# Token shift by SP transfers in place of two matmuls, score pairs in a new order

**Profiler page.** How to read it: one execution, slowest core, us unless ns; L and a number is a source line. 1 busy time by engine, 2 the same in 40 slices (tenths; PEclk the granted TensorE clock), 3 DMA queues, 4 the chain that set the end, 5 groups by cost and what they waited for, 6 DMA issues and landing times.

```text
span 586.6 us, 15017 instructions
## 1 busy us (share of the span) xinstructions
PE 526.3 (90%) x5646; PEld 374.9 (64%) x5646; DVE 435.0 (74%) x1070; ACT 440.8 (75%) x1172; POOL 391.3 (67%) x239
## 2 busy tenths in 40 slices
PE   5988999999999999999999999999979997967722
PEld 4466656687567776686766657767854875644602
DVE  3777899978858666685556787667787779978687
ACT  2373868896998799789697897899687966936624
POOL 2020197997788889999799998899757454424221
PEclk9997999999999999999999999999997999997765
DMA  8900010100200030110110200030001200000000
GB/s 299 399 3 10 1 37 1 41 21 1 56 10 2 3 93 3 33 32 2 28 39 1 65 1 2 2 75 21 3 2 36 59 21 2 1 18 1 2 18 19
DMA packets 12952, 21.47 MB, mean 37 GB/s; under 512 B 1488, under 2 KB 7504, under 8 KB 12752
## 3 DMA queue, kind: packets, MB, share of 16 engines
q1 hardware_dynamic: 12448, 20.25, 11.5%
q10 hardware_dynamic: 432, 0.25, 0.2%
HBM read 12.11 MB, written 1.05 MB: 22 GB/s over the span
## 4 chain that ended last, share of the span: by engine, by line
PE 76%; ACT 12%; DVE 7%; issue 4%; DMA 1%; POOL 1%; DVEq 0%; SPq 0%; ACTq 0%
PE ps L846 8%; PE ps L707 7%; PE ps L759 6%; PE ps L940 6%; PE ps L904 6%; PE ps L774 5%; PE ps L915 5%; PE ps L886 4%; PE ps L859 4%; PE ps L893 4%; PE ps L874 4%; PE ps L947 4%; ACT probsT L1025 2%; PE ps L719 2%; PE ps L868 2%
## 5 line engine op out<-in xcount | busy, mean ns | idle before, releaser
L629 POOL TENSOR_TENSOR inv_norm<-guarded,minus_half 128x16 f32<-128x16 f32 x32 | 93.2, 2913 | 5.1 <-DVE guarded L1403 5.0
L1092 ACT ACTIVATE probs_l<-ps,neg_max_l 128x128 f32<-128x128 f32 x256 | 90.7, 389 | 2.3 <-DVE neg_max_l L1410 1.9
L633 POOL TENSOR_TENSOR rot_a<-rot_a,rot_b 128x1024 f32<-128x1024 f32 x32 | 75.6, 2362 | 0.0
L645 POOL TENSOR_TENSOR probs_l<-probs_l,row_sum_l 128x1024 f32<-128x1024 f32 x32 | 61.0, 1905 | 17.9 <-DVE row_sum_l L1418 17.8
L846 PE MATMUL ps<-w_qkv,hT_l 128*128 128x512 f32 x128 | 65.8, 608 | 0.0
L1025 ACT ACTIVATE probsT<-ps 128x512 f32<-128x512 f32 (+1 forms) x96 | 47.1, 532 | 24.2 <-PE ps L759 24.1
L638 POOL TENSOR_TENSOR rot_a<-rot_a,inv_norm 128x1024 f32<-128x1024 f32 x32 | 60.9, 1903 | 2.3
L759 PE MATMUL ps<-ident,probs 128*128 128x128 f32 x320 | 51.3, 301 | 10.2 <-ACT probs L1006 10.2
L1092 ACT ACTIVATION_READ_ACCUMULATOR probs_l<-ps,neg_max_l 128x1 f32 x256 | 58.9, 230 | 0.0
L759 PEld LDWEIGHTS ps<-ident,probs 128*128 128x128 f32 x320 | 40.9, 155 | 24.0 <-ACT probs L1006 11.7
L1006 ACT ACTIVATE probs<-probs 128x1232 f32<-128x1232 f32 x32 | 39.4, 1233 | 21.4 <-POOL probs L608 11.7
(11 more groups left out here) (162 smaller groups left out, 1283.5 us busy)
## 6 DMA issues: line engine op xcount, KB each, us to landing
v_win<-v_win SPq DMA_DIRECT2D x56, 128.0 KB, 2.3
bias_t<-score_bias SPq DMA_DIRECT2D x1, 2464.0 KB, 16.3
layer_w<-layer SPq DMA_DIRECT2D x2, 900.0 KB, 10.6
w_qkv<-wqkv SPq DMA_DIRECT2D x2, 768.0 KB, 10.0
v_flat<-value_tables SPq DMA_DIRECT2D x4, 272.0 KB, 2.8
x_res<-x SPq DMA_DIRECT2D x4, 256.0 KB, 7.5
probs_l<-rot SPq DMA_DIRECT2D x1, 768.0 KB, 7.4
out<-x_res SPq DMA_DIRECT2D x3, 256.0 KB, 2.2
```

The costliest lines, as they stand in the source:

```text
L629: g.tensor_tensor(inv_norm[:, t], guarded[:, t], minus_half, ALU.pow).then_inc(norms_inverted.sem, 1)
L633: g.tensor_tensor(rot_a[:, t], rot_a[:, t], rot_b[:, t % 2], ALU.add).then_inc(rot_added.sem, 1)
L645: g.tensor_tensor(w, w, row_sum_l[:, t].unsqueeze(2).to_broadcast([P, LH, P]), ALU.mult).then_inc(probs_ready.sem, 1)
L1092: last = a(probs_l[:, t % 2, tile(hd)], ps.bank(it, "S", t, half)[:, tile(c)], ACT.Exp, bias=neg_max_l[:, t, hd:hd + 1], accum_out=row_sum ...
```

**Timings so far.**

- profiled execution, its own time: 588.52 us
- span of its profile: 586.6 us
- TensorE busy: 526.3 us (90%)
- VectorE busy: 435.0 us (74%)
- ScalarE busy: 440.8 us (75%)
- GpSimd busy: 391.3 us (67%)
- chain that ended last: TensorE 76%, ScalarE 12%, VectorE 7%

**Reference program.**

```python
def shift_token(t):
    t1, t2 = jnp.split(t, 2, axis=-1)
    t2 = jnp.pad(t2, ((0, 0), (1, 0), (0, 0)))[:, :-1]
    return jnp.concatenate([t1, t2], axis=-1)
...
x = x + o @ wo
h = shift_token(x)
mu = h.mean(-1, keepdims=True)
var = h.var(-1, keepdims=True)
h = (h - mu) / jnp.sqrt(var + 1e-05) * lg + lb
h = h @ w1 + b1
a, g = jnp.split(h, 2, axis=-1)
h = a * jax.nn.gelu(g, approximate=False)
x = x + h @ w2 + b2
```

**Patch.** The two shift matmuls, their constant `shift_m`, its load and GpSimd's copy are gone. SP issues five transfers per item instead: one of 127 partitions by four tiles by 64 columns, and four of one partition's 64 columns (three at tile borders, one of zeros). ScalarE copies the lower half, from SBUF. The orders of all engines and `BANK_TURNS` are new. In TensorE's order both score units of a tile stand next to each other in 22 of the 32 tiles, before in 9. The warming units go from 5 to 8.

```diff
 def ffn_groups(it):
-    yield [(("shift",), 1)]
     yield [(("hT",), 1)]
...
-WARM = [Warm(CROSS[0], 0, 5)]
+WARM = [Warm(CROSS[0], 0, 8)]
...
     "sync":
-        "Z4 L2 U4 L1 U5 L1 U19 L1 U4 L1 Z3 W1 Z1",
+        "Z4 L2 U4 L1 F1 U4 F1 U4 L1 F1 U4 F1 U4 F1 U4 F1 U4 L1 F1 U4 L1 Z1 F1 Z2 W1 Z1",
...
     "tensor":
-        "X1 V1 X1 Z2 X2 K1 X1 K1 X1 K1 X3 V3 X1 V4 X1 V4 X1 V6 X2 V1 X3 V3 X1 V2 X1 V4 X3 V1 P1 V1 X1 V3 P2 V1 U1 P1 V3 "
...
+        "X1 V1 X1 Z1 K1 Z1 X2 K1 X1 K2 X3 K1 X1 V3 X1 V4 X1 V3 X1 V7 X1 V1 X2 K1 V1 X3 V6 X1 V1 X3 V2 P1 V4 X1 P2 V4 P1 "
...
# sync
+            def shift_units(it):
+                yb, high = y[:, it.batch % RING], slice(D // 2, D)
+                if it.index:
+                    sp.wait_ge(*ps.full(before(it), "hT"))
+                else:
+                    sp.wait_ge(pads_zeroed, 2)
+                sp.wait_ge(*y_attn(same(it, "T")))
+                sp.dma_start(h_l[1:P, :, high], yb[0:P - 1, :, high]).then_inc(shifted.sem, 16)
+                for t in range(1, TILES):
+                    sp.dma_start(h_l[0:1, t, high], yb[P - 1:P, t - 1, high]).then_inc(shifted.sem, 16)
+                sp.dma_start(h_l[0:1, 0, high], v_win[0:1, 0, high]).then_inc(shifted.sem, 16)
+                yield
...
# gpsimd
-                half = slice(0, D // 2)
-                pool.wait_ge(*y_attn(same(it, "T")))
-                if it.index:
-                    pool.wait_ge(*ps.full(before(it), "hT"))
-                g.tensor_tensor(h_l[:, :, half], yb[:, :, half], one.unsqueeze(1).to_broadcast([P, TILES, D // 2]), ALU.mult).then_inc(lo_ready.sem, 1)
-                yield
...
# tensor
-                pe.wait_ge(*y_attn(same(it, "T")))
-                upper = slice(D // 2, D)
-                to = opens(it, "shift")[:, 0:TILES * D // 2].rearrange("p (t d) -> p t d", t=TILES)
-                mm(to, shift_m[:, 0], yb[:, :, upper], start=True, stop=False, skip_group_check=True)
-                mm(to[:, 1:TILES], shift_m[:, 1], yb[:, 0:TILES - 1, upper], start=False, stop=True,
-                   skip_group_check=True).then_inc(ps.fill(it, "shift"), 1)
-                yield
...
# scalar
-                act.wait_ge(*ps.full(it, "shift"))
-                a(h_l[:, :, D // 2:D], ps.bank(it, "shift")[:, 0:TILES * D // 2].rearrange("p (t d) -> p t d", t=TILES),
-                  ACT.Copy).then_inc(ps.empty(it, "shift"), 1)
+                low = slice(0, D // 2)
+                act.wait_ge(*y_attn(same(it, "T")))
+                if it.index:
+                    act.wait_ge(*ps.full(before(it), "hT"))
+                a(h_l[:, :, low], y[:, it.batch % RING, :, low], ACT.Copy).then_inc(lo_ready.sem, 1)
                 yield
...
# vector
-                dve.wait_ge(*ps.drained(it, "shift"))
+                dve.wait_ge(*shifted(it))
                 dve.wait_ge(*lo_ready(it))
```

More of the change, by code:

```diff
@@ L144 @@
     "sync":
-        "Z4 L2 U4 L1 U5 L1 U19 L1 U4 L1 Z3 W1 Z1",
+        "Z4 L2 U4 L1 F1 U4 F1 U4 L1 F1 U4 F1 U4 F1 U4 F1 U4 L1 F1 U4 L1 Z1 F1 Z2 W1 Z1",
     "gpsimd":
[4 rows of a table removed]
[4 rows of a table added]
     "tensor":
[13 rows of a table removed]
-    "scalar":
[12 rows of a table removed]
-    "vector":
[10 rows of a table removed]
[12 rows of a table added]
+    "scalar":
[11 rows of a table added]
+    "vector":
[9 rows of a table added]
 }
 BANK_TURNS = (
[L193 to L199, removed]
+    "012344567001222345670012345234673041675243106574312206547231063541063725041634172364157023165724160357024716027135421736"
+    "501736570137034270316425760431603542035740316540176512342015702134702654170326532416730216407241635724603750371264506152"
+    "072436107245610761204732504672510467235604156042735413274670134670521057346732741054162362057431267435067143520631420765"
+    "017653056741267203416720453067045126375104263514364325170624032465130742651370426513706423706531764375642371536742135740"
+    "321645732457231672341650734251670516742016375207410527460315274603274613573462134076420173645273061452703614527063145263"
+    "421570463754231706317063154206742315742317405617402135674022140231567340215673214067324105734621053462107534621220715320"
+    "546713671320546713260547132605471320654731"
 )
@@ L326, in build @@
         ident_b, mask = mask_set[:, 0:P], mask_set[:, P:3 * P].rearrange("p (v k) -> p v k", v=2)
-        shift_m = sb("shift_m", [P, 2, P])
         one = sb("one", [P, 1])
@@ L426, in build @@
         ident_in, k_in, q_in, v_in, o_in, ones_in = (sem(n) for n in ("ident_in", "k_in", "q_in", "v_in", "o_in", "ones_in"))
-        masks_in, rot_in, second_in, shift_in, bias_in, wd_in = (sem(n) for n in ("masks_in", "rot_in", "second_in", "shift_in", "bias_in", "wd_in"))
+        masks_in, rot_in, second_in, bias_in, wd_in = (sem(n) for n in ("masks_in", "rot_in", "second_in", "bias_in", "wd_in"))
         wqkv_in, layer_in = ([sem(f"{n}{l}") for l in layers] for n in ("wqkv_in", "layer_in"))
@@ L467, in build @@
         y_attn = counter("y_attn", attn)
+        shifted = Counter(sem("shifted"), [((it,), 16 * (TILES + 1)) for it in ffn])
         lo_ready = counter("lo_ready", ffn)
@@ L543, in _ @@
             sp.dma_start(layer_set[:, 0], io["layer_set"][0]).then_inc(layer_in[0], 16)
-            sp.dma_start(shift_m, io["c_shift"]).then_inc(shift_in, 16)
             load_x(3)
@@ L549, in _ @@
             sp.dma_start(score_bias, io["score_bias"]).then_inc(bias_in, 16)
-            play(ORDER["sync"], {**{k: chain(feed_units, feeds) for k, feeds in FEED_STREAMS.items()}, "U": chain(output_units, attn), "L": chain(load_units, CROSS[2:])})
+            play(ORDER["sync"], {**{k: chain(feed_units, feeds) for k, feeds in FEED_STREAMS.items()}, "U": chain(output_units, attn), "L": chain(load_units, CROSS[2:]), "F": chain(shift_units, ffn)})
             sp.wait_ge(stored, 16 * sum(len(feeds) for feeds in second.values()))
@@ L921, in ffn_units @@
                 pe.wait_ge(layer_in[l], 16)
-                pe.wait_ge(shift_in, 16)
-                pe.wait_ge(*y_attn(same(it, "T")))
-                upper = slice(D // 2, D)
-                to = opens(it, "shift")[:, 0:TILES * D // 2].rearrange("p (t d) -> p t d", t=TILES)
-                mm(to, shift_m[:, 0], yb[:, :, upper], start=True, stop=False, skip_group_check=True)
-                mm(to[:, 1:TILES], shift_m[:, 1], yb[:, 0:TILES - 1, upper], start=False, stop=True,
-                   skip_group_check=True).then_inc(ps.fill(it, "shift"), 1)
-                yield
                 pe.wait_ge(*h_ready_l(it))
@@ L1455, in constants @@
     eye = np.eye(P, dtype=np.float32)
-    shift = np.zeros((P, 2, P), np.float32)
-    shift[np.arange(P - 1), 0, np.arange(1, P)] = 1.0
-    shift[P - 1, 1, 0] = 1.0
     q, k = np.arange(P)[:, None] % WIN + WIN, np.arange(P)[None, :]
@@ L1480, in constants @@
     rot = rot.reshape(4, TILES, P, LD).transpose(2, 0, 1, 3)
-    return {"c_ident": eye, "c_shift": shift, "head": head, "own": own, "ones": ones, "rot": rot.astype(np.float32).reshape(P, -1), "mask": mask.reshape(P, -1)}
+    return {"c_ident": eye, "head": head, "own": own, "ones": ones, "rot": rot.astype(np.float32).reshape(P, -1), "mask": mask.reshape(P, -1)}
 def layout(inputs, bf16):
@@ L1524, in layout @@
         "second_weights": np.stack([w1, w2], 1), "second_set": side(inputs["L1_xattn_w_out"], rows(inputs["L1_ffn_b1"]), rows(inputs["L1_ffn_b2"])),
-        "score_bias": bias, "c_ident": c["c_ident"], "c_shift": c["c_shift"],
+        "score_bias": bias, "c_ident": c["c_ident"],
         "mask_set": side(c["c_ident"], c["mask"]).astype(bf16)}
```

**Effect.** Run time went up by 3.5%.

The changed kernel takes 605.3 us (median of four runs, 603.04 to 606.01), the kernel before 584.27 us in the runs beside it: a ratio of 1.0351, 95% interval 1.0267 to 1.0435. It is slower by 3.5%. The kernel before runs in two lengths, near 581 and near 588 us: the ratios in this document are those on record for fast runs and not the quotients of the medians, and the profile of the kernel before, at 588.52 us, is of a slow one.

A forecast was written before the change was run, and what follows sets the result against it. The prediction took TensorE to bound the kernel where the change acts. It summed 6.0 (shift) + 6.5 + 1 (score pairs) - 1 (DMA in the last item) - 1.5 (orders) = 11 us off, giving 576 us, range 567 to 586.

The forecast's parts named there:

- five issues in a row, and a wide one in pieces of 256 bytes, make 4 to 5 us an estimate from it: Shift by DMA: 4 to 5 us, estimated from a 128 KB transfer that lands 2.3 us after its issue.
- about 1 us in the last item: Last item's chain through the shift: 4.0 us of the DMA time hidden behind VectorE, about 1 us added.
- The prediction's strongest counter-case: Every feed-forward 3 us late, TensorE standing still eight times: 24 us against 12.5 saved, about 599 us; slower overall given 0.08.
- What leaves TensorE there should leave the time: From 308 to 396 us, TensorE busy all 88.00 us: work removed shortens the kernel if other engines' orders keep up.
- the 6.0 us predicted: Shift matmuls leaving TensorE: 0.75 us per item, 6.0 us off over eight items.
- its 6.5 us for nine of the tiles: Score pairs brought together in nine tiles of the third to sixth cross-attention, about 0.7 us each: 6.5 us off.
- 7.5 for the pairs: Score pairs in 13 more tiles: 6.5 us for nine in the TensorE-bound middle, 1 us for four in the last two cross-attentions.
- 1.5 lost somewhere: Rebuilt orders of all engines: another 1.5 us lost at an unnamed place.

**Why the prediction was wrong.**

**The main cause.** The shift's wide transfer, 127 partitions, ran on about one DMA engine of sixteen (share 0.07, 18 to 19 GB/s) and held SyncE for 6.8 us at the next issue. The statistics of each feed-forward item, which wait for all five transfers, came 11.4 us or more after the residual addition; with the transfer cut into 112 and 15 partitions, and nothing else changed, they came 6.3 us after it in the first and the last item, and the kernel took 573.8 us in place of 605.3. A cut into 113 and 14 gave 602.5 us: one partition moved from one piece to the other brought the slow transfer back. The Trainium skill, page "DMA: Bandwidth & Descriptors", section "Why a DMA increments its semaphore by 16 and not by 1", says that a DMA from this queue uses the largest number of engines, up to 16, that divides the size of the slowest dimension on both of its sides, and names 127 partitions as a case of one. The trace agrees: 127 and 113 ran at 18 to 19 GB/s, the piece of 112 at up to 273.

**The step that failed: "five issues in a row, and a wide one in pieces of 256 bytes, make 4 to 5 us an estimate from it".** This is the price of the shift by DMA. It was taken from a transfer of nearly the same size in 64 partitions of 2 KB, which lands in 2.3 us. Size was not the measure. In the first item the transfers took 11 us from the first issue to the statistics (134.67 to 145.45), 6 to 7 more than the estimate. With 112 and 15 partitions the same distance was 5.5 us (136.52 to 141.98), so the estimate was nearly right for a transfer spread over the engines.

**The loss was multiplied.** The prediction charged the lateness once, about 1 us in the last item, where it was 6.8 us (11.6 us from the addition to the statistics, 4.8 before). In the trace the single-row issues behind the wide transfer, the first of them held for 6.8 us, are on the chain that ended last in six of the eight feed-forward items, 48 us in all; what the slow transfer cost in time is what cutting it gave back, 31.5 us. TensorE takes its work in a fixed order, so a late item stops what stands behind it; between 144 and 148 us, behind the first late item, it ran nothing, and in the next 4 us its granted clock was 0.50, which is 1.2 GHz, the lower of its two levels. The prediction's strongest counter-case had this mechanism, with 3 us of lateness in each item and 599 us; the lateness was 5.0 us in the first item and 6.8 in the last.

**"What leaves TensorE there should leave the time" did not come true for the shift.** The two matmuls did free TensorE: with the orders of the kernel before and the wide transfer cut into 112 and 15 partitions, its busy time fell from 526.3 to 520.5 us, near the 6.0 us predicted. Yet that kernel took 584.3 us, a ratio of 1.0047 (0.9999 to 1.0095). Up to the last item's addition nothing was gained (485.68 us against 485.79), although the trace of the kernel before showed TensorE busy for 88.00 of 88 us. Part of the freed time became waiting: from 132 to 484 us TensorE stood idle for 10.5 us where it had been 7.2. The run took the matmuls out and put the transfers in, so two readings remain: TensorE did not set the pace, whatever its busy share; or the statistics that came later in some items (204.99 us against 202.84 in the second) took back what the matmuls gave. Which of them holds is not settled here.

**The score pairs were sized rightly.** 13 more tiles with both pairs side by side were to save 0.7 us of TensorE's work each, 9 us, of which the prediction counted 7.5 as time (its 6.5 us for nine of the tiles is 6.3 by that price); the score matmuls fell from 47.8 us to 38.7, by 9.1. The new orders as a whole, three more warming units among them, with the transfer cut into 112 and 15 in both kernels, were worth 10.5 us (584.3 against 573.8), where the prediction had 7.5 for the pairs less 1.5 lost somewhere, 6 us. How much of the 10.5 is the pairs and how much the rest of the orders was not taken apart. That the kernel with the cut, at 573.8 us, lands near the predicted 576 is partly luck: the 6 us counted for the shift did not come, and the orders gave 4.5 us more than was counted.

**What to carry to other kernels.**

Before a transfer is priced by its bytes, look at its partition count: 112, 15 and 64 partitions moved quickly here, 127 and 113 ran at 18 to 19 GB/s and also held the issue queue, so a count without divisors is worth cutting into a multiple of 16 and a small rest; 112 and 15 is the one such cut measured here. A transfer put in the middle of a chain must be priced from the addition that releases it to the first instruction that uses it, once for each item that the chain runs through. And a busy share of one is not yet a saving: with seven of the eight shifts taken off TensorE and given to transfers, the last item's addition moved by 0.1 us, so see whether the landmarks of the trace move before counting on it.

**What the runs showed of the hardware.**

- The number of partitions decided the spread over the DMA engines, and with it the rate: 113 partitions held the next issue for 6.1 us and ran at 18 to 19 GB/s; in 112 the same kind of pieces reached 273 GB/s and landed in 2.3 us. The packet counts (30 and 14 more per item than with 127 in one piece) fit 16, 15 and 14 engines for 112, 15 and 14 partitions and one for 113 and 127.
- A slow transfer did not only land late here. The next issue on the same queue, of 0.2 KB and to another row, took 6.8 us in place of 0.6, and the moves of `v_win` behind it were issued only after it. The hold grew with the partitions, 6.8 us behind 127 and 6.1 behind 113. How much may be waiting before the queue is held was not measured.
- Two pairs of score matmuls side by side on different rows of the array cost as much as one: 0.80 us against 0.79, and their total fell by 9.1 us when 13 of 32 tiles were brought into that state.
- After TensorE had stood still from about 143 to 149 us, its granted clock was 0.50 from 148 to 152; in the kernel before it was 1.00 over the whole stretch of 132 to 220 us, in the changed one 0.94.
